# A two-layer graph network on one core: layer one in loops of four bodies, 27 of 128 tiles picked by TensorE

### Which function is being tuned?

```python
h = relu(layernorm(x))                       # x: 6250 x 64
x = x + L0(h, src, dst, edge_weight)
h = relu(layernorm(x))
x = x + L1(h, edge_attr, src, dst)           # 200,000 edges, dst sorted

def L0(x, edge_src, edge_dst, edge_w):
    h = x @ W + b
    agg = segment_sum(edge_w[:, None] * h[edge_src], edge_dst)
    deg = segment_sum(edge_w, edge_dst)
    return relu(agg / (deg[:, None] + 1e-06))

def L1(x, edge_features, src, tgt):
    messages = gelu(concat([x[src], edge_features]) @ W_msg + b_msg)
    agg = segment_sum(messages, tgt)
    return gelu(((1 + eps) * x + agg) @ W_upd + b_upd)
```

### What does the change do?

Layer one's loops run over four bodies in place of two, 12 turns in place of 24 (a 49th body follows, as before). The additional tile of slot 2 is picked in three of the four bodies in place of one of two: 36 times in place of 24, 27 of 128 tiles. Each of these twelve takes the place of one gather. In layer two, the last group has two tiles picked and six gathered, as the other groups of slot 3, in place of eight gathered. ScalarE's loop is changed in the same way; it is left out here.

```diff
     YS = 2
-    TWOS = BODIES // 2
-    assert BODIES % 2 == 1 and not EXTRA[0][YS // 2] == 0
+    TURN = 4
+    YT = TURN - 1
+    TURNS = BODIES // TURN
+    assert BODIES % TURN == 1 and not EXTRA[0][YS // 2] == 0
     JP = [[JG - (s % 2 == 1 and EXTRA[layer][s // 2]) for s in range(SLOTS)] for layer in range(2)]
-    JPY = [JP[0], [JP[0][s] - (s == YS) for s in range(SLOTS)]]
+    JPY = [[JP[0][s] - (q > 0 and s == YS) for s in range(SLOTS)] for q in range(TURN)]
...
 # queue of loads, layer one
-            load_y(0)
-            with sp.Fori(0, TWOS - 1) as c:
-                for s in (0, 2):
-                    next_bc(0, c * 2, s)
-                next_bc(0, c * 2 + 1, 0)
-                sp.wait_ge(s_ypick, c + 1)
-                load_y(c + 1)
-                next_bc(0, c * 2 + 1, 2)
...
+            load_y(0, 1)
+
+            def lists(c, last_turn):
+                for q in range(TURN):
+                    b = c * TURN + q
+                    if q:
+
+                        if not (last_turn and q == TURN - 1):
+                            sp.wait_ge(s_ypick, c * YT + q)
+                            load_y(c + 1 if q == TURN - 1 else c, q % YT + 1)
+                    next_bc(0, b, 0)
+                    if not (last_turn and q == TURN - 1):
+                        next_bc(0, b, 2)
+
+            with sp.Fori(0, TURNS - 1) as c:
+                lists(c, False)
+            lists(TURNS - 1, True)
...
 # GpSimd
-                    with pool.Fori(0, TWOS) as c:
-                        for odd in range(2):
-                            gathers(pool.snap(c * 2 + (odd + 1)), JPY[odd])
+                    with pool.Fori(0, TURNS) as c:
+                        for q in range(TURN):
+                            gathers(pool.snap(c * TURN + (q + 1)), JPY[q])
                     gathers(BODIES, JPY[0])
...
-                    gathers(2 * BODIES, JP[1][0:SLOTS - 1] + [J])
+                    gathers(2 * BODIES, JP[1])
...
 # TensorE, layer one
-            def first(c, odd, last_body):
-                b = c * 2 + odd
+            def first(c, q, last_body):
+                b = c * TURN + q
                 for s in range(SLOTS):
                     if not (last_body and s == SLOTS - 1):
                         next_gathers(0, b, s)
-                    if odd and s == YS - 2:
-                        gather_y(c)
+                    if q and s == YS - 2:
+                        gather_y(c * YT + (q - 1))
...
-            with nc.Fori(0, TWOS, engines=(mybir.EngineType.PE,), hint_back_edge=True) as c:
-                for odd in range(2):
-                    first(c, odd, False)
-            first(TWOS, 0, True)
+            with nc.Fori(0, TURNS, engines=(mybir.EngineType.PE,), hint_back_edge=True) as c:
+                for q in range(TURN):
+                    first(c, q, False)
+            first(TURNS, 0, True)
...
 # TensorE, layer two
                     if not (last_body and s == SLOTS - 1):
                         edge_transpose(b, s, 1)
-                        if last_body and s == 1:
-                            gather(1, b, s, 1)
-                        elif not (last_body and s == 2):
-                            next_gathers(1, b, s)
+                        next_gathers(1, b, s)
...
 # VectorE, layer one
-                    if odd and s == YS - 1:
-                        y_rows(c)
-                    if not odd and not last_body and s % 2:
-                        pick_y_part(c, s // 2 * (UNITS // 2), UNITS // 2 if s == 1 else UNITS)
+                    if q and s == YS - 1:
+                        y_rows(c * YT + (q - 1))
+                    if q < YT and not last_body and s % 2:
+                        pick_y_part(c * YT + q, s // 2 * (UNITS // 2), UNITS // 2 if s == 1 else UNITS)
...
 # VectorE, layer two
-                        whole = last_body and s == 2
-                        if s % 2 == 0 and EXTRA[1][s // 2] and not whole:
+                        if s % 2 == 0 and EXTRA[1][s // 2]:
                             extra_rows(1, b, s)
-                        if not whole:
-                            picked_rows(1, b, s, 1)
-                        message_sum(b, s, 1, whole)
+                        picked_rows(1, b, s, 1)
+                        message_sum(b, s, 1)
```

More of the change, by code:

```diff
@@ L92, in two_layer_gnn @@
     YS = 2
-    TWOS = BODIES // 2
-    assert BODIES % 2 == 1 and not EXTRA[0][YS // 2] == 0
+    TURN = 4
+    YT = TURN - 1
+    TURNS = BODIES // TURN
+    assert BODIES % TURN == 1 and not EXTRA[0][YS // 2] == 0
     JP = [[JG - (s % 2 == 1 and EXTRA[layer][s // 2]) for s in range(SLOTS)] for layer in range(2)]
-    JPY = [JP[0], [JP[0][s] - (s == YS) for s in range(SLOTS)]]
-    GATHERED = [TWOS * (JPY[0][s] + JPY[1][s]) + JPY[0][s] for s in range(SLOTS)]
+    JPY = [[JP[0][s] - (q > 0 and s == YS) for s in range(SLOTS)] for q in range(TURN)]
+    GATHERED = [TURNS * sum(JPY[q][s] for q in range(TURN)) + JPY[0][s] for s in range(SLOTS)]
     SPLIT = 3
@@ L411, in next_bc, with load_y @@
                 load_bc(layer, 2 * b + (s // 2 + 3), (s // 2 + 1) % 2)
-            def load_y(c):
-                v = last_src[0].rearrange("k g e -> k (g e)")[:, bass.ds((c * (2 * SLOTS) + (SLOTS + YS)) * P, P)]
+            def load_y(c, q):
+                v = last_src[0].rearrange("k g e -> k (g e)")[:, bass.ds(
+                    c * (TURN * SLOTS * P) + (q * SLOTS + YS) * P, P)]
                 sp.dma_start(src_y[:, :, 0:P], v.rearrange("(a k) n -> a k n", a=1).to_broadcast([P, KB, P])
@@ L422, in _ @@
             sp.wait_ge(s_parts[0], UNITS)
-            load_y(0)
-            with sp.Fori(0, TWOS - 1) as c:
-                for s in (0, 2):
-                    next_bc(0, c * 2, s)
-                next_bc(0, c * 2 + 1, 0)
-                sp.wait_ge(s_ypick, c + 1)
-                load_y(c + 1)
-                next_bc(0, c * 2 + 1, 2)
[L431 to L435, removed]
+            load_y(0, 1)
[12 more added lines that the diff above has]
+            lists(TURNS - 1, True)
+            sp.wait_ge(s_ypicked, TURNS * YT)
             for u in range(UNITS - 1):
@@ L607, in first @@
                     hot(0, b, s)
-                    act.wait_ge(s_gat[s], c * (16 * (JPY[0][s] + JPY[1][s])) + 16 * (JPY[0][s] + odd * JPY[1][s]))
+                    act.wait_ge(s_gat[s], c * (16 * sum(JPY[r][s] for r in range(TURN)))
+                                + 16 * sum(JPY[r][s] for r in range(q + 1)))
                     if last_body:
@@ L618, in first @@
                         act.wait_ge(s_xrow[0], extras(0, b, s // 2))
-                    if odd and s == YS:
-                        act.wait_ge(s_yrow, c + 2)
+                    if q and s == YS:
+                        act.wait_ge(s_yrow, c * YT + (q + 1))
                     for j in range(J):
@@ L630, in first @@
                         copy_dw(0, g + 2, (s + 2) % SLOTS)
-            with act.Fori(0, TWOS) as c:
-                for odd in range(2):
-                    first(c, odd, False)
-            first(TWOS, 0, True)
+            with act.Fori(0, TURNS) as c:
+                for q in range(TURN):
+                    first(c, q, False)
+            first(TURNS, 0, True)
             act.wait_ge(s_scale, 1)
@@ L1233, in first @@
                         sums(0, b, s, DA, base1, more)
[L1235 to L1238, removed]
+            with dve.Fori(0, TURNS) as c:
+                for q in range(TURN):
+                    first(c, q, False)
+            first(TURNS, 0, True)
             def residual(u):
@@ L1287, in _, with message_sum @@
             second_pick(1)
-            def message_sum(b, s, shift, whole=False):
+            def message_sum(b, s, shift):
                 slot = (s + shift) % SLOTS
@@ L1294, in message_sum @@
                 dve.wait_ge(s_gat[slot], 16 * GATHERED[slot]
-                            + (b + (s + shift) // SLOTS + 1) * (16 * JP[1][slot]) + whole * 16 * (J - JP[1][slot]))
-                if not whole:
-                    dve.wait_ge(s_prow[1], g + 2)
-                    if slot % 2 and EXTRA[1][slot // 2]:
-                        dve.wait_ge(s_xrow[1], extras(1, b, slot // 2))
+                            + (b + (s + shift) // SLOTS + 1) * (16 * JP[1][slot]))
+                dve.wait_ge(s_prow[1], g + 2)
+                if slot % 2 and EXTRA[1][slot // 2]:
+                    dve.wait_ge(s_xrow[1], extras(1, b, slot // 2))
                 dve.wait_ge(s_msg, g + 1)
```

### Where does the old version spend its time?

The page is one execution under the profiler, slowest core; times in us unless marked ns, Lnnn a source line. Parts: engine busy times, 40 slices in busy tenths (PEclk is TensorE's granted clock), DMA queues, the critical chain, the costliest instruction groups (busy, mean ns, idle before and its releaser), DMA issues.

```text
span 5412.2 us, 104627 instructions
## 1 busy us (share of the span) xinstructions
PE 4063.3 (75%) x39051; PEld 3620.7 (67%) x39052; DVE 2705.6 (50%) x3318; ACT 1949.4 (36%) x6683; POOL 2407.3 (44%) x2541
## 2 busy tenths in 40 slices
PE   4767777777777777777786878788888788777878
PEld 4656666666666666666675777777777777777777
DVE  6444444444444444444464555555455555554554
ACT  4333333333333333333342333333333333333333
POOL 4444444444444444444425454444444444444443
PEclk8877778787777777877787888888888888898888
DMA  4211112111121111111122222222222222222221
GB/s 98 45 42 41 42 40 46 38 41 42 41 45 38 41 42 42 43 38 42 42 54 54 61 66 66 62 61 61 63 67 63 61 61 63 69 61 61 61 69 46
DMA packets 524779, 286.51 MB, mean 53 GB/s; under 512 B 283034, under 2 KB 458650, under 8 KB 524742
## 3 DMA queue, kind: packets, MB, share of 16 engines
q1 hardware_dynamic: 443910, 203.09, 14.1%
q0 software_dynamic: 80832, 82.93, 8.6%
HBM read 280.32 MB, written 5.50 MB: 53 GB/s over the span
## 4 chain that ended last, share of the span: by engine, by line
PE 74%; issue 24%; DVE 1%; ACT 0%; DMA 0%; DVEq 0%; SPq 0%; ACTq 0%
PE ps L762 36%; PE ps L769 20%; PE ps L798 8%; PE ps L919 5%; PE ps L908 2%; PE ps L791 2%; PE ps L866 0%; DVE pick_all L1103 0%; DVE h_sb L1003 0%; PE ps L826 0%; DVE ln_m L1002 0%; DVE h_sb L1014 0%; DVE sq L1022 0%; DVE ln_m L1009 0%; DVE parts L1027 0%
## 5 line engine op out<-in xcount | busy, mean ns | idle before, releaser
L762 PE MATMUL ps<-parts,pick_all 128*128 128x192 bf16 x19159 | 2016.2, 271 | 305.4 <-issue 301.4
L762 PEld LDWEIGHTS ps<-parts,pick_all 128*128 128x128 bf16 x19159 | 1850.2, 109 | 453.1 <-issue 406.2
L1103 DVE TENSOR_SCALAR pick_all<-src_bc,node_f 128x2688 bf16<-128x2688 int16 x1372 | 2119.7, 1604 | 29.8 <-issue 28.8
L499 POOL DMA_INDIRECT rows<-h_table,idx x1250 | 1184.0, 947 | 1549.2 <-ACT room L622 619.2
L499 POOL DMA_INDIRECT rows<-p_table,idx x1276 | 1207.3, 946 | 1337.0 <-ACT idx L523 987.6
L769 PE MATMUL ps<-parts,pick_all 128*128 128x192 bf16 x9555 | 1133.4, 272 | 494.4 <-issue 490.2
L769 PEld LDWEIGHTS ps<-parts,pick_all 128*128 128x128 bf16 x9555 | 901.2, 107 | 699.3 <-issue 681.3
L1131 DVE TENSOR_REDUCE rows<-ps 128x64 f32<-128x192 f32 x391 | 138.5, 354 | 948.5 <-remote 804.4
L1169 DVE TENSOR_TENSOR sums_sb<-sums_sb,ps 65x72 f32 (+1 forms) x392 | 88.4, 225 | 1029.0 <-remote 931.9
L798 PE MATMUL ps<-h_sb 128*65 128x72 f32 (+1 forms) x3136 | 250.9, 237 | 223.2 <-issue 219.0
L1301 DVE TENSOR_TENSOR room<-ps,rows 128x512 f32<-128x512 f32 x196 | 135.6, 692 | 565.4 <-PE ps L919 549.1
(11 more groups left out here) (108 smaller groups left out, 1885.2 us busy)
## 6 DMA issues: line engine op xcount, KB each, us to landing
src_bc<-last_src SPq DMA_DIRECT2D x196, 448.0 KB
ea<-in_edge_attr_dram SPq DMA_DIRECT2D x196, 256.0 KB
src_bc<-last_src SPq DMA_DIRECT2D x196, 224.0 KB
rows<-p_table,idx POOLq DMA_INDIRECT x1276
rows<-h_table,idx POOLq DMA_INDIRECT x1250
h_sb<-last_src SPq DMA_DIRECT2D x24, 224.0 KB
x_sb<-in_x_dram SPq DMA_DIRECT2D x12, 224.0 KB, 5.0
h_table<-h_sb SPq DMA_DIRECT2D x6, 224.0 KB
```

The costliest lines, as they stand in the source:

```text
L499: nc.gpsimd.indirect_dma_start(out=rows[:, s, j, 0:D], out_offset=None, in_=table[:, :], in_offset=bass.IndirectOffsetOnAxis(ap=idx[:, s, ...
L762: last = nc.tensor.matmul(psG[(s + shift) % 2], pick[layer][(s + shift) // 2 % 2][:, n, at:at + P], parts[:, n, :], start=(n == 0), stop=( ...
L1103: last = nc.vector.tensor_scalar(pick[layer][i][:, c * KB:(c + 1) * KB, :], src_bc[:, i, :, 0:w], node_f[:, c:c + 1], None, ALU.is_equal)
```

### How long did it take before?

| | before |
|---|---|
| median of 3 runs | 5409.43 us (5406.75 to 5411.02) |
| profiled execution, its own time | 5414.03 us |
| its span in the profile | 5412.2 us |
| PE busy / PEld busy | 4063.3 us (75%) / 3620.7 us (67%) |
| DVE / ACT / POOL busy | 2705.6 / 1949.4 / 2407.3 us |
| chain that ended last | PE 74%, issue 24%, DVE 1% |
| gathers in layer one / two | 1250 / 1276, about 0.95 us each |
| mean granted TensorE clock | 0.827 of full speed |

### What was expected?

The chain of waits was taken to run almost wholly over TensorE (74% of the span), partly multiplying, partly starving during gathers. 5409.4 + 8.5 (layer one's picks) + 4.4 (layer two's end) = 5422 us, range 5390 to 5446 us.

### Faster or slower?

Change in run time: -0.69%.

| | before | changed |
|---|---|---|
| median, 10 runs each | 5410.0 us (5392.3 to 5418.89) | 5373.98 us (5356.92 to 5383.58) |
| ratio to before, 95% interval | 1 | 0.9931 (0.9917 to 0.9946) |
| profiled execution / its span | 5414.03 / 5412.2 us | 5357.03 / 5355.2 us |
| mean granted TensorE clock | 0.827 | 0.847 |

The account below looks back on a forecast made before the run.

Parts of the forecast that it names:

- 0.71 us more for each body turned into a picking one: Layer one: 4.21 us pick less 3.5 us of starving given back; 12 even bodies turned, 8.5 us more.
- The 12 loop turns that it saves I put at nothing: Layer one's loop ends: saving 12 turns gains nothing, since TensorE crosses them inside a starved stretch.
- 4.4 us for the new end of layer two: Last group of layer two: 98 matmuls cost 8.4 us, fewer gathers and a filled wait return some 4 us.
- The alternation of 110 and 115 us: Layer one: pairs of bodies alternate between about 115 and 110 us, with a period of two loop turns.
- the short form: Layer one's pairs of about 110 us; if held, about 2.7 us less per pair over part of 24 pairs.

### Why was the prediction wrong?

- **The outcome and its main cause.** 5422 us was forecast, 5373.98 us was measured, ratio 0.9931 (0.9917 to 0.9946). The main cause of the gain is the twelve tiles that TensorE picks in place of gathers. With the changed kernel's loops, loads and end, but those twelve tiles gathered as before, the kernel had a ratio of 1.0044 (1.0023 to 1.0065) to the kernel before. The picks are worth 0.9931 / 1.0044 = 0.989, about 60 us or 5 us each. Loops of eight with the same 27 tiles show the same (0.9928 against 1.0044 in one session).

- **The step that failed: 0.71 us more for each body turned into a picking one.** The prediction compared odd bodies (which pick the additional tile) with even ones in the kernel before, found the odd ones 0.71 us longer although the pick takes 4.21 us, and added 12 x 0.71 = 8.5 us. In place of that, turning one body of four into a picking one made the four 5.3 us shorter (226.0 to 220.7 us). The gathers that a body issues are those of the next body. So the even body ahead of a picking one already had the saved gather, and the odd one, which paid for the pick, sent the full number; the difference between them is not the effect of a pick. Reading more bodies would not have helped: over 22 pairs of the same trace the odd ones are 0.3 us longer. What the kernel before does not have at all is a picking body in front of another picking one, and in loops of four that is the short kind: 53.8 and 53.6 us in the changed kernel, 53.8 us in a kernel with its two picks adjacent, against 55.8 to 56.1 us for a picking body in front of one that doesn't pick and 56.0 to 56.2 us for the reverse, away from the loop's end. One more pick, in the body between two picking ones, turns one of each of the last two kinds into the short kind: 2.0 and 2.4 of the 5.3 us lie there.

- **What the time was made of.** Per turn of four bodies, two picks against three in loops of four, TensorE's idle time without a semaphore fell from 62.7 to 57.9 us, and with its waits for VectorE from 64.7 to 59.2 us. Two things can be read. The body that now picks idles 13.3 us in place of 17.1, with the same 25 gathers: not picking, it sent them in bursts of 12 and 13, picking, in bursts of 6, 6 and 13. The pick holds slot 2's rows back and so cuts the long burst in two, and the idle time begins only some 5 us into a burst (at 1083.47 us in the changed kernel a burst begins, at 1089.08 the gaps). The body ahead of it sends one gather fewer, 6 and 13 in its second half in place of 7 and 13, and idles 13.2 us in place of 14.5. TensorE's busy time stayed at 161 us: the 49 matmuls added cost 4.2 us (85.8 ns each), and those that both kernels have cost 3.9 us less. Nearly 3 us of that is in the half picks, 138.3 and then 130.4 ns each. The two together, -5.5 of idle time and +0.3 of busy time, come to 5.2 of the 5.3 us. The granted clock over the middle of layer one rose from 0.78 to 0.82, which fits the cheaper matmuls; but the half picks are those that come singly during the bursts, and a lone one is shown at 0.24 us or more, so fewer lone ones would make the mean fall as well. How much is the clock's, and whether the clock rose because the starved stretches grew shorter, is not shown. The prediction took the cost of all other matmuls as given.

- **"The 12 loop turns that it saves I put at nothing".** Wrong, with the sign against the change. With 26 tiles, the same loads and the same end, loops of four took 1.0077 times as long as loops of two (1.0044 and 0.9967), 42 us, though there are half as many loop ends. With loops of two bodies VectorE never waits longer than 0.4 us before a pick; a loop of four fetches its code anew. The instruction queue q8 carried 22 packets and 0.36 MB before, 208 packets and 3.41 MB after: (3.41 - 0.36) / 12 = 0.25 MB in each turn, 16.4 KB in a packet. The Trainium skill, page "Runtime: NRT & Kernel Launch", section "Instruction fetch mechanics", has instructions refilled in blocks of 16 KiB into a store of 128 KiB for TensorE, and a taken branch to a target outside the current window of two blocks stalled until the block is fetched. On the block the trace agrees, with 16.4 KB in a packet. On the window it doesn't: a turn of two bodies has some 1530 matmuls and weight loads of TensorE, at the section's 256 instructions in a block an estimate of six blocks, and its 24 turns were run with 22 packets in q8 and 15 in the other instruction queue. At each crossing VectorE starts its pick some 3 us late (38.4 us in 11 waits against 8.2 us in 20) and TensorE waits for it (20.4 us in 11). The half behind the crossing was 2.6 us longer; the remaining 1 us of each turn I can't place. That the fetches are what makes the crossing dear is argued from these waits; no run changes the fetches alone. Nor was a loop of four with 26 tiles run with the old order of loads, so a part of the 42 us may be the gain by the order, which was smaller in the longer loop. Loops of eight bodies halve the crossings and were 1.1 us shorter per four bodies in the profile, not clear of the noise in the timed runs.

- **What the prediction did not see: the order of two loads.** The changed queue issues the additional tile's small load ahead of the body's first load of sources, not behind it. That alone, in the kernel before, gave 0.9971 (0.996 to 0.9982). In the changed kernel the old order gave 0.9945 beside 0.9935 in one session, no clear difference; in a session in which all kernels took 2% longer, recorded on the same chip, it gave 1.0006 (0.9994 to 1.0017). I can't say why the gain vanished there: the changed kernel itself did not run in that session, and how the order saves time was not found. So what the twelve picks are worth is known only from the other sessions.

- **4.4 us for the new end of layer two.** With that end alone the kernel took 1.0009 (0.9994 to 1.0024) times as long, 5 us. The size fits; it is at the edge of what can be measured.

- **The alternation of 110 and 115 us.** The prediction's way to a faster kernel was that loops of four bodies hold the short form and give about 5375 us. The time came out there, but by another mechanism, which is luck: with the loops of four and 26 tiles the kernel got slower, and its pairs lasted 112.8 us on average, not 110.

- **The account.** New end +0.1%, order of the load -0.4% (-0.3% by itself), loops of four +0.8%, twelve picks -1.1%: together -0.7%. This divides the measured change and does not check it, since each step is a quotient of neighbouring ratios (1.0009, 0.9967, 1.0044, 0.9931) and they multiply to the last one by construction. The ratios have intervals of some 0.12 to 0.21% to either side, so single terms are uncertain by about that; the largest two are clear of it.

### What carries over to other kernels?

Where two variants of a loop body alternate, their difference is not the effect of what sets them apart if a body issues work for the next one: count which body pays and which one saves, and ask whether the new kernel has a sequence of bodies that the old one has not: here a picking body in front of a picking one. Read a diff of loads for their order too, not only for their number; a load of 224 KB issued 18 us earlier was worth 0.3% in the kernel before. And look at the instruction queues of the page before a loop is made longer: here the loop that was fetched once showed no wait at its end, and the one that was fetched in each turn did.

### What did the runs show of the hardware?

- While GpSimd sends gathers, single matmuls of TensorE start 0.7 to 1.4 us apart with no semaphore to wait for, although the instruction queues carry 22 packets in the whole execution of the kernel before. These gaps, 62.7 us per four bodies before, are nearly all of TensorE's idle time in the middle of layer one (641.5 us of 2300), and no run here shows what causes them. They begin some 5 us into a burst, so the same 25 gathers cost TensorE 13.3 us of idle time in bursts of 6, 6 and 13 and 17.1 us in bursts of 12 and 13.
- The granted clock from 300 to 2600 us was 0.78 or 0.79 in every kernel with 26 tiles and 0.81 or 0.82 in those with 27 (0.80 in the session in which every kernel took 2% longer). In that stretch loops of four did 15589 matmuls with 26 tiles and 16479 with 27.
- Loops of four and of eight bodies fetch the same 3.41 MB in all, loops of two 0.36 to 0.38 MB.
- The kernel before ran at 5399.33 to 5410.0 us in three sessions and at 5511.76 us in one. The same code, the changed kernel with the old order of the load, ran at 5383.68 and 5514.39 us in two sessions that are both recorded on chip 1. From the first store of layer two's table to the first store of the output, where all kernels run the same loop, the profiles of the session with the longer times took 2656 and 2659 us and the others 2572 to 2596. A ratio of one session is to be set beside one of another only with care.
